# A new order of turns for two interleaved sequences on four engines of a six-stage decoder kernel

## The edit

Of the four lists of `TURNS` those for tensor, vector and scalar are written anew (that for pool is unchanged), and nothing else. For each letter p, q, h, k, s, m and n the sum of the turns in a list is as before (for tensor 416 p, 416 q, 11 h, 11 k, 12 s; for vector 445 p, 445 q, 17 s, 14 m, 14 n; for scalar 302 p, 302 q, 11 h, 11 k, 2 s). The old tensor list also had 30 turns of w, in nine places; the new one has none, so that `weave` takes these 30 after the end of the list. The tensor list in full, of the others the last lines:

```diff
@@ -25,43 +25,43 @@
 
 TURNS = {
     "tensor":
-        "p2 q2 h1 k1 q2 p1 q1 p3 q1 p2 q1 p2 s2 q1 p3 s1 p2 s1 q2 p3 s2 q1 s1 p1 q1 s1 q1 p3 s1 p1 s3 p2 q1 p1 q1 p3 q1 "
-        "p2 q1 p3 q1 p1 q1 p3 q1 p1 q1 p2 q1 p1 q1 p2 q1 p3 q1 p1 q2 p2 q2 p1 q6 p3 q4 p1 q3 p1 q2 h1 q1 p1 q2 p1 q1 h1 "
-        "p1 h1 q1 p2 q1 h1 p9 q1 p4 q3 p1 w3 p1 q1 w8 q1 w6 k1 w3 k1 q1 p2 q2 k1 w2 p2 q2 p9 q1 p4 q2 p1 q1 p1 q3 k1 q3 "
-        "w3 q3 p2 w1 q2 p2 w1 p7 q1 p3 q1 p3 q2 p1 w3 q2 p1 q8 p2 q3 p1 q1 p1 q1 p9 q4 p1 q1 p1 q2 p1 q2 p2 q2 p1 q3 p1 "
-        "q2 p1 q1 p1 q1 p1 q1 p7 q2 p3 q1 p2 q1 p2 q1 p3 q3 p3 q3 p2 q1 p2 q1 p4 q1 p2 q1 p1 q3 p3 q1 p3 q2 p1 q2 p3 q2 "
-        "p1 q1 p2 q2 p2 q1 p2 q3 h1 q1 h1 q2 p1 h1 p1 q2 h1 q2 p1 q1 h1 p1 q4 h1 q2 p1 q1 p2 q7 p3 q2 p3 q5 p3 q2 p3 q4 "
-        "p3 q4 p2 k1 p3 q1 k1 p2 q1 k3 q1 k1 p3 q1 p4 q2 p1 q1 p1 q3 p1 q2 p1 q1 p8 q3 p3 q3 p7 q1 p2 q1 p2 q2 p2 q1 p5 "
-        "q1 p1 q2 p5 q2 p9 q1 p2 q3 p2 q3 p3 q1 p3 q1 p2 q1 p3 q7 p1 q6 p2 q6 p1 q4 p5 q2 p2 q3 p1 q2 p1 q1 p2 q5 p1 q1 "
-        "p1 q5 p1 q1 p2 q4 p2 q2 p3 q7 p1 q6 p1 q6 p1 q4 p3 q2 p1 q4 p1 q1 p2 q1 p1 q2 p1 q3 p1 q1 p2 q4 p1 q1 p1 q1 p1 "
-        "q1 p1 q2 p1 q1 p2 q1 p2 q1 p3 q1 p1 q2 p1 q1 p1 q1 p1 q1 p1 q1 p2 q3 p1 q1 p2 q2 p2 q2 p1 q1 p1 q1 p1 q1 p1 q1 "
-        "p1 q3 p3 q1 p2 q1 p1 q2 p2 q1 p1 q1 p1 q1 p1 q1 p1 q1 p3 q1 p1 q3 p1 q2 p1 q3 p1 q2 p1 q1 p2 q1 p1 q2 p1 q1 p2 "
-        "q1 p3 q1 p3 q1 p2 q1 p1 q1 p1 q3 p1 q2 p1 q1 p1 q1 p1 q1 p1 q2 p1 q1 p1 q1 p1 q1 p1 q1 p1 q1 p4 q1 p2 q2 p2 q3 "
-        "p2 q10 p1 q2 p1 q2 p5 q7",
+        "p2 q2 h1 k1 q1 p2 q1 p1 q1 p2 q1 p1 q1 p3 q1 p2 q1 p2 q1 p1 q1 p2 q2 p1 s2 q1 p4 q1 p1 q2 p5 q2 s1 p3 q1 p3 q1 "
+        "p4 q2 p2 q1 p4 q2 p3 q1 p2 q2 p1 q2 s1 q2 p1 q2 p2 s1 q4 s2 p1 q2 s2 p1 q1 p1 s1 q3 p2 q2 s2 q1 p2 q2 h1 q1 h1 "
+        "p9 q1 p1 q2 p2 h1 p1 q1 h1 p1 q1 p1 q3 k2 p2 q2 k1 p2 q2 p9 q1 p4 q2 p1 q1 p1 q3 k1 q4 p2 q2 p11 q2 p4 q2 p1 q1 "
+        "p1 q9 p2 q3 p1 q1 p2 q1 p7 q2 p1 q6 p1 q3 p2 q1 p2 q2 p1 q2 p2 q2 p2 q1 p5 q2 p4 q1 p1 q1 p2 q3 p2 q1 p3 q2 p2 "
+        "q1 p2 q1 p3 q1 p4 q1 p2 q1 p1 q3 p4 q1 p3 q2 p3 q2 p3 q3 p4 q4 h1 q2 p1 h1 p1 q1 h2 q2 h1 p1 q2 p1 q3 h1 q6 p2 "
+        "q1 p1 q7 p3 q2 p3 q5 p3 q2 p3 q4 p3 q1 p2 q3 k1 p3 k1 q1 p2 q1 k2 q1 k1 p1 q1 k1 p5 q2 p1 q1 p1 q3 p1 q3 p1 q3 "
+        "p2 q3 p7 q3 p2 q2 p4 q3 p2 q2 p9 q1 p2 q3 p2 q2 p1 q1 p3 q1 p3 q1 p2 q1 p3 q3 p1 q3 p1 q1 p2 q2 p1 q4 p2 q4 p1 "
+        "q1 p2 q1 p1 q4 p3 q1 p2 q1 p1 q3 p1 q1 p1 q1 p1 q1 p2 q2 p1 q1 p1 q2 p1 q1 p2 q1 p1 q1 p1 q3 p2 q1 p2 q2 p1 q2 "
+        "p1 q2 p3 q3 p1 q1 p1 q1 p1 q1 p1 q1 p1 q2 p1 q3 p1 q1 p1 q4 p1 q4 p1 q1 p1 q1 p2 q2 p2 q1 p1 q4 p1 q1 p1 q3 p1 "
+        "q1 p3 q2 p1 q1 p1 q1 p1 q2 p2 q1 p1 q1 p1 q1 p1 q2 p1 q1 p2 q1 p2 q1 p3 q3 p2 q2 p1 q3 p1 q2 p1 q2 p1 q1 p1 q4 "
+        "p1 q1 p1 q1 p1 q2 p1 q2 p3 q1 p2 q2 p1 q3 p1 q1 p2 q1 p2 q1 p1 q3 p1 q1 p2 q1 p1 q2 p1 q1 p1 q2 p1 q1 p3 q1 p1 "
+        "q2 p1 q1 p2 q2 p3 q1 p2 q2 p1 q2 p1 q1 p1 q1 p1 q1 p1 q3 p1 q2 p1 q2 p1 q1 p1 q1 p1 q1 p5 q1 p1 q1 p2 q2 p2 q1 "
+        "p3 q2 p2 q11 p1 q2 p4 q1 p1 q2 p1 q4",
     "vector":
...
-        "q5 p17 q1 p5 q1 p2 q3 p2 q7 p1 q5 p8 q1 p1 q1 p1 q18",
...
+        "p1 q1 p1 q1 p1 q1 p1 q1 p2 q1 p2 q6 p3 q9 p5 q1 p3 q10",
     "scalar":
...
-        "q1 p3 q1 p1 q1 p1 q1 p1 q1 p1 q1 p1 q2 p1 q1 p1 q1 p1 q1 p1 q2 p2 q2 p3 q2 p1 q1 p1 q1 p1 q4 p2 q1 p2 q6",
...
+        "p1 q1 p2 q4",
     "pool":
         "p2 q2 h1 k1 h2 k2 p8 q8",
 }
```

## What the kernel has to compute

```python
x = _layernorm(x + _L0_attn_ref(...))            # A: local window (32) + 64 latents, 16 heads
x = _layernorm(x + _L0_xattn_ref(x, ctx_1024, ...))  # B: 3 rounds of slot attention over 1601 rows, GRU
x = _layernorm(x + _L0_ffn_ref(...))             # C: 16-head attention, 8 experts, top 2 for v and output
x = _layernorm(x + _L1_attn_ref(...))            # D: state-space scan, 256 channels x 16 states
x = _layernorm(x + _L1_xattn_ref(ctx_1024, x, mask, ...))  # E: 8 heads, keys = 1601 context rows + 256 own
x = _layernorm(x + _L1_ffn_ref(...))             # F: softmax gate, argmax picks one of 8 experts
return x                                         # (16, 256, 128) float32

# the core of E, the longest stage
xn, ln = _ln(x, g_x, b_x), _ln(latents, g_l, b_l)
q = ln @ w_q
k, v = jnp.split(jnp.concatenate([xn, ln], axis=1) @ w_kv, 2, axis=-1)
sim = jnp.einsum('bhid,bhjd->bhij', q * scale, k)
attn = jax.nn.softmax(jnp.where(m, sim, -jnp.finfo(sim.dtype).max), axis=-1)
return _ln(jnp.einsum('bhij,bhjd->bhid', attn, v) @ w_out, g_o, b_o)
```

## Where the time went without the edit

| | |
|---|---|
| time, median of 3 runs | 776.71 us (775.7 to 788.09) |
| profiled execution, span of the slowest core | 774.6 us |
| spans of the 8 cores | 767.9 to 774.6 us |
| mean granted TensorE clock of die 0 / die 1 | 0.970 / 0.968 |
| ScalarE (ACT) busy | 373.8 us (48%) |
| VectorE (DVE) busy | 535.9 us (69%) |
| GpSimd (POOL) busy | 88.8 us (11%) |

### Profiler output for the unedited kernel

How to read it: one execution, slowest core, us unless ns; L and a number is a source line. 1 busy time by engine, 2 the same in 40 slices (tenths; PEclk the granted TensorE clock), 3 DMA queues, 4 the chain that set the end, 5 groups by cost and what they waited for, 6 DMA issues and landing times.

```text
span 774.6 us, 12624 instructions; the slowest of 8 cores (767.9 to 774.6 us)
## 1 busy us (share of the span) xinstructions
PE 688.8 (89%) x4796; PEld 506.9 (65%) x4796; DVE 535.9 (69%) x1233; ACT 373.8 (48%) x939; POOL 88.8 (11%) x55
## 2 busy tenths in 40 slices
PE   4999989999769699998888849999999999999985
PEld 3677678988548588996766524554565666676653
DVE  3996858676888787776898799967545455453264
ACT  0355556666543456434752245525454456447521
POOL 2000303000275408540000000000000000000000
PEclk9899999999979889999999979999999999999999
DMA  6740000000000000000000000000000000000000
GB/s 149 185 133 2 1 1 1 1 1 1 0 1 1 0 1 1 2 1 1 1 1 1 0 0 1 1 1 1 1 1 1 2 1 1 2 1 1 2 2 14
DMA packets 20921, 10.07 MB, mean 13 GB/s; under 512 B 5806, under 2 KB 20604, under 8 KB 20860
## 3 DMA queue, kind: packets, MB, share of 16 engines
q1 hardware_dynamic: 20028, 9.00, 4.7%
q10 hardware_dynamic: 832, 0.26, 0.1%
HBM read 9.00 MB, written 0.26 MB: 12 GB/s over the span
## 4 chain that ended last, share of the span: by engine, by line
PE 66%; DVE 19%; ACT 7%; issue 5%; DMA 1%; SPq 1%; DVEq 0%; ACTq 0%
PE ps L1989 7%; PE ps L2003 7%; PE ps L1974 6%; PE ps L1418 5%; PE ps L1011 3%; PE ps L1689 3%; PE ps L1020 3%; PE ps L1937 3%; PE ps L1393 2%; DVE area L1790 2%; PE ps L1921 2%; PE ps L673 2%; PE ps L704 2%; DVE area L1466 2%; DVE area L1483 2%
## 5 line engine op out<-in xcount | busy, mean ns | idle before, releaser
L2200 ACT ACTIVATE area<-ps 128x512 f32<-128x512 f32 (+1 forms) x128 | 70.9, 569 | 118.4 <-PE ps L1989 118.2
L2098 DVE CUSTOM_DVE_ANT_0 area<-ps,area 128x512 f32<-128x512 f32 (+1 forms) x128 | 81.7, 683 | 51.4 <-PE ps L1974 51.4
L1602 POOL TENSOR_TENSOR area<-area 128x2048 f32<-128x2048 f32 x16 | 72.3, 4537 | 146.1 <-DVE area L1502 112.5
L1989 PEld LDWEIGHTS ps<-ident,area 128*128 128x128 f32 (+1 forms) x480 | 52.4, 141 | 54.2 <-issue 31.1
L1989 PE MATMUL ps<-ident,area 128*128 128x128 f32 (+1 forms) x480 | 74.8, 282 | 7.0 <-ACT area L2191 4.1
L1974 PE MATMUL ps<-area 64*128 64x512 f32 (+1 forms) x256 | 65.1, 598 | 13.4 <-DVE area L2098 10.1
L2003 PE MATMUL ps<-area 128*64 128x128 f32 (+1 forms) x960 | 74.8, 283 | 0.0
L1418 PE MATMUL ps<-ident,area 128*128 128x128 f32 x512 | 67.6, 289 | 0.0
L1418 PEld LDWEIGHTS ps<-ident,area 128*128 128x128 f32 x512 | 64.7, 205 | 1.4 <-issue 1.1
L2003 PEld LDWEIGHTS ps<-area 128*64 128x64 f32 (+1 forms) x960 | 50.4, 135 | 18.6 <-issue 16.7
L2191 ACT ACTIVATE area<-area 128x1857 f32<-128x1857 f32 x32 | 58.7, 1836 | 5.0 <-DVE area L2143 4.9
(11 more groups left out here) (353 smaller groups left out, 1292.9 us busy)
## 6 DMA issues: line engine op xcount, KB each, us to landing
area<-in_ctx SPq DMA_DIRECT2D x4, 768.0 KB
kvT<-in_L_ffn_Wq SPq DMA_DIRECT2D x1, 512.0 KB, 5.5
kvT<-in_L_ffn_Wk SPq DMA_DIRECT2D x1, 512.0 KB, 6.2
e_wkv<-in_L_xattn_w_kv SPq DMA_DIRECT2D x1, 512.0 KB, 5.0
f_we<-in_L_ffn_We SPq DMA_DIRECT2D x1, 512.0 KB
e_mask<-in_mask_BxS_bf SPq DMA_DIRECT2D x2, 200.1 KB, 4.6
X<-in_x ACTq DMA_DIRECT2D x2, 128.0 KB, 2.8
kvT<-in_L_ffn_Wv SPq DMA_DIRECT2D x1, 256.0 KB, 6.5
```

The source lines that it names most:

```text
L1602: mark(g, "pool", g.tensor_tensor(z.e[n % 2].rearrange("p (h d e) -> p h d e", h=4, e=CE), over(z.mix[:, i, 4 * j:4 * j + 4, :].unsqueeze( ...
L1989: m = pe.transpose(ph[0:erows(t), P * (2 * (t % 2) + r):P * (2 * (t % 2) + r) + P], SE.s[n % 2][:, r, P * t:P * t + erows(t)], ident[:, :])
L2098: mark(v, "vector", v.tensor_tensor_reduce(out=z.s[n % 2][:, r, lo:hi], in0=pf[:, r, 0:hi - lo], in1=z.neg[:, lo:hi], scale=1.0, scalar=z. ...
L2200: mark(a, "scalar", a.activation(z.pT[g % E_RING][0:q, 0:len(t), :, :].rearrange("p t r q -> p (t r q)"), ph[0:q, 0:2 * P * len(t)], ACT.C ...
```

## On the chip

The kernel now needs 4.7% more time.

The kernel with the new order takes 816.01 us (median, 810.21 to 825.69) where the kernel before, in all its runs, has a median of 782.4 us (775.7 to 804.39). The ratio, from undisturbed runs alone, is 1.047 with a 95% interval of 1.041 to 1.053: slower by 4.7%. In a later comparison the same kernel was at 808.62 us, ratio 1.035 (1.030 to 1.041).

The account below looks back on a forecast made before the run. TensorE was taken to bound the kernel (busy 688.8 of 774.6 us). 776.7 - 7 (fillers) + 2.7 (fillers at the end) - 3 (overlap) - 2 (holes) = 767.4, rounded to 768 us, range 750 to 788 us.

Parts of the forecast that it names:

- 2 us gained in the holes: 210 to 230 and 450 to 470 us: holes idle TensorE some 18.6 us; rearrangement closes or opens others, 2 us gained.
- the strongest way to the other side: 210 to 230 us: one more hole, 9.5 us plus 5 us clock, fillers 2.7 us, 794 us; slower by over 2%: 0.15.
- 7 us gained by taking 30 filler products out of the middle: 110 to 185 us: fillers take 8.2 us of a nearly full TensorE; moving them takes 7 us off the path.
- 2.7 us lost because they come last: End of the span: 8.2 us of fillers behind the last product group at 769.07 us end at 777.3, 2.7 us late.
- 3 us gained at the end by more overlap: Thin tail, normed rows from 758.50 and 771.71 us: the two sequences finish closer together, 3 us gained.

## Looking back

### Why the prediction was wrong

The prediction was 768 us, slightly faster; the kernel became 4.7% slower (3.5% in a later comparison).

**The main cause: the new order makes TensorE wait longer in three stretches and run more of its work at half clock; nothing else was changed.** Over the 8 cores, from the changed kernel's second trace against the one before, the mean span grew by 30.9 us (771.2 to 802.1). By stretch, as medians over the cores:

- until the first sequence has left A: 91.5 to 96.3 us, not by idle time but at half clock (told below);
- first stretch with longer waits, from the second one's leaving A until the first has finished B: 67.8 to 75.5 us, TensorE idle 3.0 to 8.1 us;
- second, until the second sequence has finished B: 77.4 to 86.9 us, idle 19.8 to 26.4 us;
- both parts of C together: 155.0 to 156.8 us;
- third, through D and E, until the first sequence has left E: 299.5 to 308.2 us, idle 21.4 to 29.7 us;
- from there to the last normed rows: 34.6 to 32.2 us.

The three marked stretches lose 25.9 us, and TensorE's idle time grows by 20.0 us in them. Over the whole span its idle time grew by 11.6 us (83.9 to 95.5), since less of it is left at the start and at the end, and its busy time by 19.2 us. The time at half clock went from 47.9 to 91.3 us, and 24.7 of these 43.4 us lie in stage A.

The runs with parts of the new order bring the stretches back one by one. With it only between the end of B and the entry into E the kernel took 791.6 us (1.014), and the second stretch was 86.3 us. With it from E on alone the kernel took 789.8 us (1.011), and the third stretch was 309.1 us. With it up to E the kernel took 809.9 us (1.036).

**Step that failed first: the rearrangement was taken to be neutral on the waits (2 us gained in the holes).** The assumption was that it closes as many waits as it opens, in place of a comparison of the lists; measured, TensorE's idle time grew by 20.0 us in the three stretches. The traces show places where an engine has a step ahead of one that another engine waits for. In the new lists ScalarE has the copy of the second sequence's late context (L1906) behind the whole activation chain of a GRU, while TensorE has the next transposes (L1881) ahead of its other work. The changed kernel, core 0, ScalarE and then TensorE:

```profile
134.94 0.46 ACT L1275 ACTIVATE area<-ps,eps 128x256 f32<-128x256 f32 x1
135.43 0.42 ACT L1278 ACTIVATE area<-area 128x256 f32<-128x256 f32 x1
135.75 0.76 ACT L1906 ACTIVATE kvT<-ps,e_ln 128x512 f32<-128x512 f32 x1
```

```profile
132.56 0.60 PE L1881 MATMUL ps<-ident,area 128*128 128x128 f32 x4
136.57 0.66 PE L1881 MATMUL ps<-ident,area 128*128 128x128 f32 x4 [3.41 <-ACT kvT L1906]
```

The kernel before, same core, had the copy right behind the transposes:

```profile
127.35 0.78 ACT L1906 ACTIVATE kvT<-ps,e_ln 128x512 f32<-128x512 f32 x1 [0.92 <-PE ps L1881]
128.19 0.66 PE L1881 MATMUL ps<-ident,area 128*128 128x128 f32 x4 [0.26 <-ACT kvT L1906]
```

The wait went from 0.26 to 3.41 us (3.4 on seven of the cores, 2.7 on one). That is 3.2 of the 5.1 us by which TensorE's idle time grew in the first stretch; no run moved this copy alone. The second place is the start of GpSimd's work for stage C. VectorE of the changed kernel (core 2, its second trace), then GpSimd, then TensorE:

```profile
211.14 4.59 DVE L1177 TENSOR_TENSOR area<-area 128x256 f32<-128x256 f32 x1
215.76 4.55 DVE L1180 TENSOR_TENSOR area<-area 128x256 f32<-128x256 f32 x1
```

```profile
210.85 9.19 POOL L1602 TENSOR_TENSOR area<-area 128x2048 f32<-128x2048 f32 x2 [89.33 <-DVE area L1502]
```

```profile
220.37 1.22 PE L998 MATMUL ps<-area,b_A 128*128 128x256 f32 x2 [7.41 <-DVE area L1180]
```

And VectorE of the kernel before (core 0):

```profile
209.51 0.42 DVE L1177 TENSOR_TENSOR area<-area 128x256 f32<-128x256 f32 x1
209.97 4.57 DVE L1180 TENSOR_TENSOR area<-area 128x256 f32<-128x256 f32 x1
```

L1180, an addition that takes 0.42 us elsewhere in the trace, lasts 4.57 us when GpSimd is at work. In the old order L1177 was started 0.16 us ahead of GpSimd's start (209.67 us) and only L1180 was caught. In the new one VectorE released GpSimd (L1502) one step earlier, and both steps were caught, two GpSimd instructions long, with TensorE waiting for them. Its wait went from 4.05 to 7.41 us, on every core alike. No run moved this release alone either. The Trainium skill, page "SBUF — State Buffer", section "SBUF: two separate sides", says that GpSimd and a VectorE instruction with two SBUF inputs share a pair of ports as an exclusive lock, which the one that starts first keeps for its whole instruction. The trace agrees: the two stretched steps are as long as GpSimd's two instructions together (9.1 and 9.19 us).

**The clock follows the waits.** With the three longest waits of the second sequence's last part of stage B filled by products that nobody reads, the granted clock there rose from 0.82 to 0.92 and the stretch went from 86.9 to 83.5 us. That took away 13.6 us at half clock, twice the 6.8 us that the new order had added there. So by this measure at most 3.4 of the 9.5 us lost there were the fallen clock; most of the loss is the longer waits (idle time 19.8 to 26.4 us). The page "TensorE: Matmul & The Clock Gate" of the Trainium skill, in Part 1, has the clock at 1.2 GHz after idleness and at 2.4 GHz when busy; by that rule the filling should keep the clock up, and the trace agrees. The prediction had this only as the strongest way to the other side (one more hole, 9.5 us idle with 5 us of lowered clock behind it, 794 us). That had the right direction and the right kind of loss, but it had one hole where there were three longer stretches, and about half of the size.

**Step: 7 us gained by taking 30 filler products out of the middle.** With only the fillers moved the kernel was at 1.001 (0.997 to 1.006), so nothing was gained. In the stretches that had held them TensorE's idle time grew by 4.3 us and 9.9 us at half clock appeared. From 110 to 185 us TensorE was busy for 71.45 of 75 us, fillers included, but that did not mean that each of its instructions was on the path. **Step: 2.7 us lost because they come last.** The size was too high: in the changed kernel the span ends 4.3 us after the last normed rows are begun (810.90 us), where it ended 2.9 us after them before; about 1.4 us.

**Step: 3 us gained at the end by more overlap.** This came nearly as forecast. The two sequences end 5.7 us apart instead of 13.2, and from the first one's leaving E to the second one's last normed rows it is 32.2 us (778.70 to 810.90, the slowest core) where it was 34.6 us (737.09 to 771.71): 2.4 us. The 8.7 us lost through D and E outweigh it. With the new order from E on alone the same stretch took 309.1 us against 299.5, so that loss comes with the order of E itself. TensorE's wait for the exponentials of ScalarE grew from 4.1 to 9.8 us in both kernels, which is 5.7 of the 8.3 us of idle time; which place of the lists it comes from stays open. The old order behind a new one also loses some 6 us from E on, so the costs of the parts do not add up.

**What nobody priced: the start.** In the new order the first sequence leaves stage A after 89.3 us on the fastest core and after 103.3 us on the slowest; before it was 88.6 to 96.0 us. The time is that of the slowest core, so this adds up to 7 us. With the new order only in stage A the spread is there too (89.2 to 101.8 us). With the 25.8 us that the stages behind it lose in sum (medians over the cores) it makes up to 33 us, against 31.6 us between the spans of the slowest cores (774.6 and 806.2 us).

### What to carry to other kernels

When only the order of in-order engines changes, counts of work tell nothing: find, for each pair of engines, the step that another engine waits for, and see what now stands ahead of it; a busy share of 89% leaves enough waits to lose 4%. A cross-engine wait costs its own length and then some clock, and filling it with idle products gave back only clock here (3.4 us). Where VectorE and GpSimd meet, the traces suggest placing VectorE's steps with two SBUF operands ahead of the release of GpSimd, if TensorE waits for them; no run here tested that alone.

### What the runs showed of the hardware

**TensorE can stay at half clock while the records show it busy.** Stretch of 30 us near the start on core 0, changed kernel, then the kernel before (busy us of PE, PEld, DVE, ACT and POOL, then PEclk, DMA share, GB/s):

```profile
15.00:45.00 30.00, 28.73 (x107) 19.64 (x106) 19.14 (x70) 8.61 (x19) 0.00 (x0) 0.60 0.82 199
```

```profile
15.00:45.00 30.00, 27.43 (x147) 19.87 (x148) 27.97 (x99) 9.10 (x20) 0.00 (x0) 0.94 0.64 151
```

It is busy for 28.7 of 30 us at a mean clock of 0.60, with no wait over 1.3 us; from 21 to 45 us it is busy without a gap, at 0.50. How long this lasts at a time differs from core to core with the same program (10 to 34 us in the changed kernel's first trace), and the cores leave stage A in groups, near 90, 96 and 102 us. It goes with the order: with the new order only in stage A it was again 10 to 34 us, and in the kernel before it was 0 to 14 us. The Trainium skill, "TensorE: Matmul & The Clock Gate", Part 1, calls half clock the idle state; here one wait of 1.3 us stands at the start of 24 us without a gap, and what keeps the clock down stays open.

**A third clock level on pairs of cores.** In the first trace of the changed kernel cores 2 and 3, and cores 6 and 7, were granted 0.81 for 125 and 132 us, here on core 3:

```profile
310.00:350.00 40.00, 39.87 (x267) 35.25 (x265) 25.49 (x35) 19.29 (x67) 22.34 (x5) 0.81 0.00 1
```

It cost core 2 some 14 us: cores 0 and 2 left stage A at 96.5 and 96.6 us, and core 2, with the level, ended at 815.1 us, core 0 at 801.2. On the other die it was 10.6 us (core 6 against core 4, 806.3 and 795.7 us). The stretch in which the second sequence finishes B and the next one took 90.4 and 87.2 us on core 2, 86.9 and 77.2 us on core 0. No other trace of this study shows the level, the second one of the same kernel included, and there the ratio was 1.035 instead of 1.047. So it is not shown to belong to the order. The slowest core without it was at 807.9 us, so it can account for that difference; the other executions behind the 1.047 have no trace. The Trainium skill, "TensorE: Matmul & The Clock Gate", Part 1, names a limit of 13/16 (0.8125) for a whole die when at least three of its cores run dense matmuls; the level agrees, but here it held two cores of each die and not the two others.
